# Eight expert numbers loaded at the head of each turn of the experts loop, on TensorE

## The chip, the cores and the metric

The kernel runs on one core of a Trainium2 chip. Its time is device microseconds (us) of one execution. The engines have their own instruction streams and meet at semaphores: PE (TensorE) multiplies matrices, DVE (VectorE) and ACT (ScalarE) work element by element, POOL (GpSimd) here mostly starts indirect transfers, and SP (SyncE) starts the ordinary ones. Each engine has a sequencer that reads its stream in order: it handles register instructions, waits and branches itself and hands matmuls and the like on to the engine proper. In the trace the sequencer's own instructions carry a q behind the engine's name (SPq, and PEldq for PE).

## The reference, cut to what matters

A small vision tower with 21,632 tokens (128 images, 13 x 13 patches) of width 128: a patch embedding, a hashed attention, and a block with attention and a mixture of eight experts. The change lies in the experts only. What they compute, cut:

```python
t = h.reshape(b * s, d)
probs = jax.nn.softmax(t @ gate_W + gate_b, axis=-1)
idx = jnp.argmax(probs, axis=-1)
gw = jnp.max(probs, axis=-1)
hid = jax.nn.gelu(jnp.einsum('nd,edf->enf', t, W1) + b1[:, None, :])
out_all = jnp.einsum('enf,efd->end', hid, W2) + b2[:, None, :]
onehot = jax.nn.one_hot(idx, E, dtype=t.dtype)
out = jnp.einsum('ne,end->nd', onehot, out_all)
out = out * gw[:, None]
```

One expert per token counts, so the kernel sorts the tokens by expert and runs each tile of 128 tokens through its one expert.

## The kernel before, in words

Four stages follow one another: patch_tokens, lsh_attention, ffn_attention and experts. The last one, `experts`, first computes for each of 176 slots (tiles of 128 sorted tokens, padded per expert) two numbers that lie in SBUF: `tile_expert` (0 to 7) and `tile_row` (where the tile's rows begin in the sorted array in HBM). Since they are data, an engine that needs one loads it into a register with `value_load`; the program calls that instruction TENSOR_LOAD, and two or three register instructions go with it (an address, a bounds computation and a check, SEQ_ASSERT).

For each tile s five engines work as a pipeline:

- SP, `load` (L1775 to L1783): loads both numbers, then starts the transfer of the expert's first weights w1 (L1780) and of the tile's rows xs (L1783), six tiles ahead. There are eight buffers of each, so tile s waits for tile s - 8 to be done with them (semaphores h and ys).
- PE, three pieces: `turn_rows` transposes the rows (L1817, tile moe_x; it waits for the transfer), `first` makes the hidden layer (L1825, four f32 matmuls that the trace shows as eight, tile moe_h; it waits for moe_xt, and for DVE to have emptied moe_h two tiles earlier, semaphore pre), and `second` makes the output (L1834, tile moe_y; it waits for the GELU). The second weights w2 of all experts lie in SBUF, and `second` picks its expert's by a register. `expert_of` (L1807) loads that register.
- ACT: `features` copies the transposed rows out of PSUM (moe_xt, L1859), `gelu` (L1865, moe_hid).
- DVE: `hidden` adds the first bias (L1884, moe_pre), `result` adds the second, scales and adds the residual (L1892, L1894, L1897: moe_ids, moe_sums, moe_ys). It loads its own copy of the expert number, also at L1807.
- POOL: writes the tile's rows to their places in the output (L1797).

The order on each engine is written out by hand. On PE, step s is `first(s + 2)`, `turn_rows(s + 3)`, `second(s)`. `tiles` (L1668) lays out the 176 steps: eight unrolled, then a loop of 20 turns of eight steps, then eight unrolled. c is the step's place in its turn. `loaded` is a dictionary that lives while the program is written: `expert_of` emits a load only for a c that isn't in it, and `step` empties it at c == 0.

Of the kernel before, what the change touches and what calls it, by code (L numbers as in the profile page):

```python
# [39 lines left out]
BODY = 8  # L40
# [9 lines left out]
def after(eng, sem, value):  # L50

    if isinstance(value, int) and value <= 0:
        return
    eng.wait_ge(sem, value)  # L54
# [33 lines left out]
class Names:  # L88
# [5 lines left out]
    def sem(self, name):  # L94
        if name not in self.sems:
            self.sems[name] = self.ctx.enter_context(self.nc.semaphore(f"{self.stage}_{name}"))
        return self.sems[name]
# [1570 lines left out]
def tiles(eng, step):  # L1668

    for s in range(BODY):  # L1670
        step(s, s, 0)
    with eng.Fori(0, SLOTS // BODY - 2) as it:  # L1672
        for c in range(BODY):
            step(it * BODY + (c + BODY), c, it + 1)
    for s in range(SLOTS - BODY, SLOTS):
        step(s, s % BODY, s // BODY)


def experts(nc, ident, sorted_dram, out, run, lanes_in, cols_in, w1_dram, weights):
# [5 lines left out]
    with ExitStack() as ctx:  # L1685
# [22 lines left out]
        with nc.Block() as block:  # L1708
            @block.sync
            def _(sp):  # L1710
                sp.dma_start(lanes[:], lanes_in).then_inc(sem("const"), 16)
                sp.dma_start(col[:], cols_in).then_inc(sem("const"), 16)
                sp.wait_ge(sem("zeros"), 1)
                sp.dma_start(sorted_dram[ZERO_ROW:ZERO_ROW + 128, :], zeros[:]).then_inc(sem("none"), 16)
                sp.wait_ge(sem("none"), 16)
# [53 lines left out]
        def has(s):  # L1769

            return not isinstance(s, int) or 0 <= s < SLOTS

        with nc.Block() as block:
# [30 lines left out]
            def expert_of(eng, loaded, s, c):  # L1804

                if c not in loaded:
                    loaded[c] = eng.value_load(tile_expert[0:1, bass.ds(s, 1)], min_val=0, max_val=NE - 1)  # L1807
                return loaded[c]

            @block.tensor  # L1810
            def _(pe):
                loaded = {}

                def turn_rows(s, k, turn):
                    pe.wait_ge(sem(f"load{k}"), 16 * (turn + 1))
                    after(pe, sem("xt"), s - 1)
                    nc.tensor.transpose(ps_x[k % 2][:, 0:128], xs[k][:, 0:E], ident[:]).then_inc(sem("xT"), 1)  # L1817

                def first(s, k, turn):
                    p = k % 2  # L1820
                    pe.wait_ge(sem(f"w1{k}"), 16 * (turn + 1))
                    pe.wait_ge(sem("xt"), s + 1)
                    after(pe, sem("pre"), s - 1)
                    for f in range(FC):
                        last = nc.tensor.matmul(ps_h[p][:, f * 128:(f + 1) * 128], w1[k][:, f * 128:(f + 1) * 128],  # L1825
                                                xt[p][:], start=True, stop=True)
                    last.then_inc(sem("h"), 1)

                def second(s, p, c):
                    e = expert_of(pe, loaded, s, c)  # L1830
                    pe.wait_ge(sem("gelu"), s + 1)
                    after(pe, sem("sums"), s - 1)
                    for f in range(FC):
                        last = nc.tensor.matmul(ps_y[p][:, 0:E], hid[p][:, f, :],  # L1834
                                                w2_sb[:, bass.ds(e * (FC * E) + f * E, E)], start=f == 0,
                                                stop=f == FC - 1)
                    last.then_inc(sem("y"), 1)

                def step(s, c, turn):
                    if c == 0:  # L1840
                        loaded.clear()
                    if has(s + 2):
                        first(s + 2, (c + 2) % BODY, turn + (c + 2) // BODY)
                    if has(s + 3):
                        turn_rows(s + 3, (c + 3) % BODY, turn + (c + 3) // BODY)
                    second(s, c % 2, c)
                turn_rows(0, 0, 0)
                turn_rows(1, 1, 0)
                first(0, 0, 0)
                turn_rows(2, 2, 0)  # L1850
                first(1, 1, 0)
                tiles(pe, step)

            @block.scalar
# [173 lines left out]
```

## Time and profile before

| what | value |
|---|---|
| median of 3 runs | 3137.6 us (3134.38 to 3139.08) |
| the profiled execution's own time | 3156.22 us |
| its span, first to last instruction | 3154.4 us |
| PE busy over the span | 2672.4 us (85%) |
| DVE, ACT, POOL busy | 1980.4, 1615.1, 1712.4 us |
| mean granted TensorE clock | 0.948 |

The clock is given as a share of 2.4 GHz; it has two levels, 1 and 0.5 (1.2 GHz), so a mean in between says how much of a stretch passed at each. The experts stage is the last 470 us or so of the span. In the rows below, times in front are us from the start of the span. "x8" behind a row says that eight instructions are merged in it, and "[0.34 <-issue]" that the engine stood idle for 0.34 us before it and that the profile shows no releaser. A chain of waits is followed back from the last instruction of a stretch: at each step to what released it, or to the instruction ahead of it on its engine.

### The profile page before, as it was taken

The page shows a single profiled execution, that of the slowest core. Times are in us where ns is not written, and L with a number is a line of the kernel's source. Part 1 is how long each engine was busy: PE and PEld are TensorE (multiplying, and loading weights), DVE is VectorE, ACT ScalarE, POOL GpSimd, SP SyncE. Part 2 cuts the span into 40 slices and gives each one's busy share as a digit, 9 for nine tenths or more (in the row PEclk, how much of TensorE's full clock was granted, in tenths as well). Part 3 has the DMA queues.
Part 4 walks back from the last instruction along what each step waited for, and adds up shares of the span by engine and source line. Part 5 has one row for each costly group of instructions (what it writes and reads, how often), then busy time and mean ns, then how long its engine had stood idle before and what let it go on. Part 6 is the DMA issues. An engine that isn't in the chain of part 4 may idle for free. (4 is left out here: it accounts for less than half of the span.)

```text
span 3154.4 us, 91707 instructions
## 1 busy us (share of the span) xinstructions
PE 2672.4 (85%) x33498; PEld 1761.3 (56%) x33499; DVE 1980.4 (63%) x3887; ACT 1615.1 (51%) x2641; POOL 1712.4 (54%) x2925
## 2 busy tenths in 40 slices
PE   4996888887878878765999999999999992888887
PEld 2553444444444445443566666666666661777776
DVE  6994676767777777652456666656665653455554
ACT  3554666656666666551555555555555540444443
POOL 5884677677777767661244444444444455333333
PEclk9997999999999999985999999999999995999999
DMA  6312454444545544440111111111211111555554
GB/s 269 124 68 61 144 149 145 147 142 144 150 148 150 145 148 138 146 140 21 29 51 57 57 57 57 56 57 56 90 56 57 57 54 57 175 177 180 176 180 139
DMA packets 218013, 351.29 MB, mean 111 GB/s; under 512 B 65456, under 2 KB 122928, under 8 KB 216496
## 3 DMA queue, kind: packets, MB, share of 16 engines
q1 hardware_dynamic: 200256, 296.83, 31.5%
q0 software_dynamic: 15232, 37.98, 3.3%
q10 hardware_dynamic: 2160, 11.45, 0.9%
q8 instruction: 249, 4.08, 0.6%
q14 instruction: 116, 0.95, 0.1%
HBM read 299.40 MB, written 46.57 MB: 110 GB/s over the span
## 5 line engine op out<-in xcount | busy, mean ns | idle before, releaser
L943 POOL TENSOR_TENSOR lsh_scr<-lsh_scr,lsh_nmb 128x507 f32<-128x507 f32 x512 | 583.5, 1172 | 286.2 <-DMA lsh_nmb<-maxima 283.3
L1465 DVE TENSOR_REDUCE att_nmx<-att_s 128x6 f32<-128x1014 f32 x256 | 310.7, 1214 | 277.6 <-PE att_s L1202 277.4
L762 ACT ACTIVATE lsh_scr<-lsh_scr 128x1014 f32<-128x1014 f32 x256 | 267.9, 1047 | 363.5 <-POOL lsh_scr L943 363.1
L1371 ACT ACTIVATE att_prob<-att_s 128x1014 f32<-128x1014 f32 x256 | 260.0, 1016 | 194.4 <-PE att_s L1202 193.2
L1640 POOL DMA_INDIRECT t_sorted<-att_rows,att_dest x192 | 190.1, 990 | 287.5 <-DVE att_dest L1568 240.5
L1797 POOL DMA_INDIRECT out<-moe_ys,moe_ids x176 | 169.6, 964 | 299.4 <-DVE moe_ys L1897 294.7
L844 DVE SCALAR_TENSOR_TENSOR lsh_scr<-lsh_fac,lsh_s 128x2028 f32<-128x2028 bf16 x128 | 287.8, 2249 | 64.5 <-PE lsh_s L629 64.3
L852 DVE TENSOR_REDUCE lsh_nm<-lsh_scr 128x12 f32<-128x2028 f32 x128 | 290.3, 2268 | 4.4
L778 ACT ACTIVATE lsh_fac<-lsh_s,lsh_col 128x2028 bf16<-128x2028 f32 x128 | 249.6, 1950 | 68.0 <-PE lsh_s L629 66.4
L1834 PE MATMUL moe_y<-hT,moe_hid 128*128 x1408 | 202.5, 287 | 41.3 <-issue 36.1
L231 PE MATMUL tok_pst<-tok_xg,tok_w 128*128 128x384 f32 (+1 forms) x520 | 193.0, 527 | 42.2 <-DMA tok_w<-in_wtok 29.3
L1197 PE MATMUL att_s<-att_kp,att_qp 32*128 32x169 f32 x2048 | 219.7, 332 | 8.0 <-ACT att_kp L1420 4.3
L1197 PE MATMUL att_s<-att_qp,att_kp 32*128 32x169 f32 x2048 | 217.1, 330 | 0.5 <-issue 0.5
L1834 PEld LDWEIGHTS moe_y<-hT,moe_hid 128*128 128x128 f32 x1408 | 170.4, 191 | 77.7 <-issue 75.8
L1884 DVE TENSOR_TENSOR moe_pre<-moe_h,hT 128x512 f32<-128x512 f32 x176 | 121.7, 692 | 138.8 <-PE moe_h L1825 136.7
L1825 PE MATMUL moe_h<-moe_xt,moe_w 128*128 128x128 f32 x1408 | 196.1, 283 | 10.9 <-DVE moe_pre L1884 8.9
L1617 POOL TENSOR_TENSOR att_nwt<-att_rstd 128x16 f32<-128x16 f32 x213 | 45.8, 215 | 263.6 <-DVE att_rstd L1498 252.5
L1825 PEld LDWEIGHTS moe_h<-moe_xt,moe_w 128*128 128x128 f32 x1408 | 172.1, 193 | 25.6 <-issue 20.5
L1197 PEld LDWEIGHTS att_s<-att_kp,att_qp 32*128 32x128 f32 x2048 | 153.2, 187 | 50.5 <-issue 43.6
L1859 ACT ACTIVATE moe_xt<-moe_x,moe_col 128x128 f32<-128x128 f32 x176 | 80.5, 457 | 193.3 <-PE moe_x L1817 193.3
L231 PEld LDWEIGHTS tok_pst<-tok_xg,tok_w 128*128 128x128 f32 x520 | 96.6, 193 | 137.2 <-issue 71.0
L1197 PEld LDWEIGHTS att_s<-att_qp,att_kp 32*128 32x128 f32 x2048 | 151.0, 185 | 32.6 <-issue 29.4
(261 smaller groups left out, 6444.0 us busy)
## 6 DMA issues: line engine op xcount, KB each, us to landing
lsh_nmb<-maxima SPq DMA_DIRECT2D x128, 676.0 KB, 4.3
moe_w<-in_w SPq DMA_DIRECT2D x176, 256.0 KB, 3.0
lsh_nmb<-maxima SPq DMA_DIRECT2D x256, 169.0 KB, 4.8
moe_xs<-t_sorted SPq DMA_DIRECT2D x176, 129.0 KB, 2.9
att_rb<-reciprocals SPq DMA_DIRECT2D x64, 338.0 KB
tok_blk<-in_xblk SPq DMA_DIRECT2D x14, 896.0 KB, 4.6
hT<-in_ximg ACTq DMA_DIRECT2D x8, 1352.0 KB, 17.4
tok_pat<-in_xpatch SPq DMA_DIRECT2D x13, 832.0 KB, 6.2
```

The source lines that it names most:

```text
L231: last = nc.tensor.matmul(acc, w_sb[:, s, :], xg[g % NX][:, s, 0:m * IMG], start=s == 0, stop=s == SRC - 1)
L762: fn(p[:, 2 * x:2 * x + 2, :], p[:, 2 * x:2 * x + 2, :], ACT.Exp, scale=scale).then_inc(sem("exp"), 1)
L778: fn(fac[:], ps_s[:, :, 0:3 * T], ACT.Relu, bias=col[:, 3:4], scale=2.0).then_inc(sem("fe"), 1)
L844: nc.vector.scalar_tensor_tensor(scr[s.mod(1, 2)][im][:], fac[:], 30.0, ps_s[:, :, 0:3 * T], ALU.add, ALU.mult).then_inc(sem("stt"), 1)
L852: nc.vector.tensor_reduce(nm[im][:, :, 0:4].rearrange("p x j -> p j x"), scr[s.mod(1, 2)][im][:, :, :].rearrange("p j (x t) -> p j x t", t ...
L943: nc.gpsimd.tensor_tensor(v, v, nmb[im][:, :, j, :], ALU.add).then_inc(sem("sub"), 1)
L1197: mm(ps_s[:, j, g * T:(g + 1) * T], w[at, g, im, 0:128], x[at, g, im, 0:T], start=True, stop=True)
L1371: fn(prob[im][:, j:j + 2, :], ps_s[:, j:j + 2, 0:3 * T], ACT.Exp, scale=scale).then_inc(sem("exp"), 1)
L1465: nc.vector.tensor_reduce(nmx[im][:, :, 32 * j + D:32 * j + D + 33:32].rearrange("p x j -> p j x"), ps_s[:, j:j + 2, 0:3 * T].rearrange("p ...
L1640: nc.gpsimd.indirect_dma_start(sorted_dram[:, :], bass.IndirectOffsetOnAxis(ap=dest[p][:, c:c + 1], axis=0), rows[p][:, c, :], None).then_ ...
L1825: last = nc.tensor.matmul(ps_h[p][:, f * 128:(f + 1) * 128], w1[k][:, f * 128:(f + 1) * 128], xt[p][:], start=True, stop=True)
L1834: last = nc.tensor.matmul(ps_y[p][:, 0:E], hid[p][:, f, :], w2_sb[:, bass.ds(e * (FC * E) + f * E, E)], start=f == 0, stop=f == FC - 1)
```

## The change

PE's `step` loads the expert numbers of all eight tiles of a turn at its head, at c == 0, into eight registers; `second` then finds its register in `loaded` and emits no load.

```diff
                 def step(s, c, turn):
                     if c == 0:
                         loaded.clear()
+                        for k in range(BODY):
+                            expert_of(pe, loaded, s + k, k)
                     if has(s + 2):
                         first(s + 2, (c + 2) % BODY, turn + (c + 2) // BODY)
```

The number of loads stays 176. PE's stream in the loop body, where a turn begins, before; L1807 is the load, and one of these groups stands in each of the eight steps:

```order
L1672 UNCONDITIONAL_BRANCH
L1672 ISA
L1822 ISA
L54 REGISTER_ALU
L1825 MATMUL moe_h<-moe_xt,moe_w 128x128 x4
L54 REGISTER_ALU
L1817 MATMUL moe_x<-ident,moe_xs 128x128
L1807 ISA
L1807 TENSOR_LOAD moe_tile_expert
L1807 ISA x2
L54 REGISTER_ALU
L1834 ISA
```

The load stands behind the first layer's matmuls and the transpose, and ahead of the second layer's.

The same place on PE after the change; the pair of L1807 rows stands eight times in a row (left out in the middle), the last with two register instructions instead of three:

```order
L1672 UNCONDITIONAL_BRANCH
L1672 ISA
L1807 TENSOR_LOAD moe_tile_expert
L1807 ISA x3
...
L1807 TENSOR_LOAD moe_tile_expert
L1807 ISA x2
L1821 ISA
L1825 MATMUL moe_h<-moe_xt,moe_w 128x128 x4
L1817 MATMUL moe_x<-ident,moe_xs 128x128
L54 REGISTER_ALU
L1834 ISA
```

All eight loads moved ahead of the turn's first matmul; between the transpose and the second layer none is left, in this step or in the seven that follow. DVE's, SP's, ACT's and POOL's streams hold the same instructions as before.

## Rows read from the trace of the kernel before

**Rows 1.** Chain of waits that ended at 2885 us, from 2860: shares by line.

```profile
by line: issue 26.7%; SPq L1777 20.4%; SPq L1778 19.0%; SPq L1780 16.2%; SPq L1783 16.1%; SPq L54 1.2%; SPq L85 0.7%; SPq L1672 0.6%
```

**Rows 2.** Busy time by stretch: PE, PEld, DVE, ACT, POOL (xcount), clock, DMA share, GB/s.

```profile
2900.00:3000.00 100.00, 89.13 (x662) 76.77 (x661) 54.74 (x157) 42.41 (x78) 36.79 (x40) 1.00 0.58 179
```

**Rows 3.** Waits from 2720 to 3120 us: us in total, times, longest.

```profile
PE moe_y L1834 <- issue: 33.8, 97, 0.6
...
PEld moe_x L1817 <- DMA moe_xs<-t_sorted: 0.9, 1, 0.9
```

**Rows 4.** Timeline, SP and PE's weight loads (start, us); line L1783's landing time.

```profile
2908.14 0.33 SPq L1783 DMA_DIRECT2D moe_xs<-t_sorted  x1
...
2911.15 0.15 PEld L1817 LDWEIGHTS moe_x<-ident,moe_xs 128*128 128x128 f32 x1
...
DMA to landing us min/median/max: 2.6/2.9/3.1
```

**Rows 5.** Chain of waits, SP's pieces in one tile and the next (start, us).

```profile
2874.96 0.27 SPq L1777
...
2875.59 0.28 SPq L1778
...
2876.38 0.33 SPq L1780
...
2878.83 0.33 SPq L1780
```

**Rows 6.** Lines L1807, L54, 2902.6 to 2904: ns min/median/max, first to last start.

```profile
L1807 PEldq FUSED_REGOPS  x2: 42/96/151, 2903.1 to 2903.5; - x2
...
L54 PEldq EVENT_SEMAPHORE  x3: 51/51/51, 2902.6 to 2903.8; - x3
```

**Rows 7.** Line L1807 from 2740 to 3120 us, PE's loads.

```profile
L1807 PEldq TENSOR_LOAD <-moe_tile_expert x148: 297/311/532, 2740.4 to 3119.9; - x148
```

**Rows 8.** Line L1672 at a turn's end, and the timeline there, PE.

```profile
L1672 PEldq FUSED_REGOPS  x1: 50/50/50, 2752.3 to 2752.3; - x1
...
2752.64 1.04 PE L1825 MATMUL moe_h<-moe_xt,moe_w 128*128 128x128 f32 x7
```

**Rows 9.** Timeline, PE's weight loads of two tiles early in the stage.

```profile
2703.20 0.97 PEld L1834 LDWEIGHTS moe_y<-hT,moe_hid 128*128 128x128 f32 x8
...
2705.22 0.97 PEld L1834 LDWEIGHTS moe_y<-hT,moe_hid 128*128 128x128 f32 x8
...
2706.53 0.30 PEld L1825 LDWEIGHTS moe_h<-moe_xt,moe_w 128*128 128x128 f32 x2 [0.34 <-issue]
```

**Rows 10.** Timeline, PE in the attention stage, after a pause and without; clock of 1183:1187.

```profile
1183.17 1.16 PE L712 MATMUL lsh_g<-lsh_sqr,lsh_mean_w 128*128 128x338 f32 x2 [3.12 <-ACT lsh_vr L805]
...
1184.97 2.34 PE L720 MATMUL lsh_g<-lsh_osb,lsh_sel 128*128 128x338 f32 x4
...
1199.66 0.81 PE L712 MATMUL lsh_g<-lsh_sqr,lsh_mean_w 128*128 128x338 f32 x2 [0.50 <-ACT lsh_vr L805]
...
1200.82 1.41 PE L720 MATMUL lsh_g<-lsh_osb,lsh_sel 128*128 128x338 f32 x4
...
1183.00:1187.00 4.00, 3.83 (x14) 2.03 (x14) 0.74 (x2) 3.44 (x4) 3.06 (x14) 0.57 0.28 67
```

**Rows 11.** Timeline, PE: second layer of tiles 0, 8, 168 and 175.

```profile
2693.89 1.15 PE L1834 MATMUL moe_y<-hT,moe_hid 128*128 x8 [0.27 <-ACT moe_hid L1865]
...
2712.93 1.15 PE L1834 MATMUL moe_y<-hT,moe_hid 128*128 x8
...
3125.57 1.15 PE L1834 MATMUL moe_y<-hT,moe_hid 128*128 x8
...
3143.39 1.15 PE L1834 MATMUL moe_y<-hT,moe_hid 128*128 x8 [0.67 <-ACT moe_hid L1865]
```

**Rows 12.** Timeline, PE waiting for rows of a tile, the stage's last transfers.

```profile
3131.92 0.33 PE L1817 MATMUL moe_x<-ident,moe_xs 128*128 128x128 f32 x1 [1.21 <-DMA moe_xs<-t_sorted]
3132.78 1.15 PE L1834 MATMUL moe_y<-hT,moe_hid 128*128 x8 [0.53 <-issue]
```

## The prediction

> **What bounds the kernel now.** I read the chain of waits first, then the busy table of the same stretch, the waits, and at last single rows of the timeline. In the page's chain SP's sequencer stands far ahead of any engine, all of it in the experts stage. Asked in the middle of the loop, the chain consists of SP alone: its two register loads (L1777, L1778), its two transfer starts (L1780, L1783) and the short steps between them [rows 1]. No semaphore holds it: SP works its instructions off one after another. PE is busy for 89% of that stretch at full clock [rows 2], which looks like a bound and isn't quite. The waits list hardly any time in which PE waits for a transfer [rows 3], but that is because the engine still has matmuls queued while its sequencer waits: a tile's rows are ordered at 2908.14, land some 2.9 us later, at 2911.04, and the transpose's weight load begins at 2911.15 [rows 4]. So SP sets the pace and PE follows each landing. PE's own register load then shows as the "issue" idle ahead of moe_y, 33.8 us over 97 times [rows 3]: it comes after the landing, but it costs nothing, since PE's next work can't start before SP's next transfer lands.
>
> The pace: tile 8's second layer starts at 2712.93 and tile 168's at 3125.57 [rows 11], 412.64 us for 20 turns, 20.63 us per turn of eight tiles.
>
> **What PE could do by itself.** Early in the stage, with six tiles loaded ahead, PE runs faster. Two tiles follow at 2703.20 and 2705.22, 2.02 us apart, with no gap; after every second tile `first` waits 0.34 us [rows 9] for DVE to empty moe_h. A turn of such work is 8 x 2.02 + 3 x 0.34 = 17.2 us (the fourth wait falls into the head of the next turn). So PE has 20.63 - 17.2 = 3.4 us per turn to spare under SP's pace. That slack is the cover of the whole change.
>
> **What the change takes away.** Seven of eight loads no longer stand between the transpose and the second layer. Worth under SP's pace: nothing, as said. At the very end, where the last transfers have landed, one 0.53 us gap ahead of moe_y goes [rows 12].
>
> **What it adds.** All eight loads stand at the head, with everything of the turn queued behind them on PE: `first`, the transposes, `second`. DVE (moe_h), ACT (moe_x) and through them POOL and, by its buffers, SP wait for these.
>
> One load on PE's sequencer: its first register instruction starts at 2903.1 and the next instruction that isn't the load's starts at 2903.8 [rows 6], so 0.7 us; I take 0.72. From below: SP's two successive loads start 0.63 us apart [rows 5], 0.27 of it the load itself. From above: PE's longest load took 532 ns instead of the median 311 [rows 7], which would make 0.94. The nearest row is PE's own. SP's pair also shows that a second load does not start under the first: 0.28 behind 0.27, with the check in between. Eight loads: 8 x 0.72 = 5.8 us.
>
> What of it lies beside other work: at a turn's end PE's sequencer is barely ahead of the engine. It leaves the branch at 2752.35, and the next turn's first matmul starts 0.3 us later, at 2752.64 [rows 8]: no queue of matmuls is left that would cover more. So nearly all of the 5.8 us is idle time of the engine; I take 5.9, with the instruction (L1821) that follows the loads.
>
> In that pause everything else drains, so the turn's first tiles are ready at once, and SP fills its free buffers: transfers are then no limit. But 17.2 + 5.9 = 23.1 us is more than SP's 20.63. PE becomes the bound.
>
> **The clock.** In the attention stage PE pauses 3.12 us ahead of L712; then L712 takes 1.16 us and L720 2.34, against 0.81 and 1.41 behind a pause of 0.50, and the granted clock of 1183 to 1187 is 0.57, mostly the 1.2 GHz level [rows 10]. The loss: from L712's start to L720's 1.80 us against 1.16, plus 2.34 - 1.41, together 1.57 us. I charge 1.6 us per turn, since a pause of 5.9 us is nearly twice as long. From below it costs 0 (PE's short gaps in the loop leave the clock at 1.00 [rows 2]), from above perhaps 3.2, were the low level to last twice as long.
>
> The Trainium skill, TensorE: Matmul & The Clock Gate, HAM oscillation, describes the same pattern: bursts with long pauses between them start cold each time, and the transition is paid in every round. By it the 1.6 us recurs in all turns; without it the turn stays 23.1 us. The rows of the attention stage side with it.
>
> **The sum, on the profiled execution.** A turn becomes 17.2 + 5.9 + 1.6 = 24.7 us, 4.07 more than 20.63. Start: the head stands ahead of `first(2)`; unrolled, with no address to compute, a load is about 0.05 us shorter (the shorter of its two register instructions took 42 ns [rows 6]), 8 x 0.67 = 5.4 us, and tile 0 is that much later. Tiles 0 to 8 took 19.04 us [rows 11] and would take 24.7: 5.4 + 5.7 = 11.1. Twenty turns: 20 x 4.07 = 81.4. The last seven tiles took 17.82 us [rows 11]; with all rows landed early they would take 7 x 2.15 = 15.1: -2.7. The last head is unrolled: -0.4. Sum: 11.1 + 81.4 - 2.7 - 0.4 = +89 us, 3156.2 + 89 = 3245 for a profiled execution. The median of the runs lies 18.6 us below the profiled execution; carried over, 3137.6 + 89 = 3227 us.
>
> **Rivals.**
>
> 1. The clock does not fall, or only in some turns. For it: the work between two pauses is dense, and before the change the stretch from 2900 stays at 1.00 with its gaps [rows 2]. Against it: the attention stage [rows 10]. Then a turn is 23.1, 2.47 more: 20 x 2.47 + (5.4 + 23.1 - 19.0) - 3.1 = +56, 3193 us.
>
> 2. The loads of a group overlap: PE's sequencer starts the next load before the first returns. For it: nothing in PE's trace shows two loads in succession. Against it: SP's pair [rows 5], which runs one behind the other. A head below 3.4 us (0.43 us per load) fits under SP's pace, if the clock holds; below 1.8 us it fits even if it falls. Then the change does nothing: 3138 us.
>
> The Trainium skill, DMA: Bandwidth & Descriptors, Latency and other measured facts, gives a floor of about 600 ns for a tensor_load and says that the compiler unrolls four-fold to amortize it. An estimate by that page: two rounds of four, 1.2 us per head, and no change of the time; in series it would be 4.8 us. The trace's 0.31 us lies below that floor already, and its pair on SP is not amortized.
>
> 3. The other side, faster: the head fits under SP's pace as in rival 2, and in seven of eight tiles PE's load no longer falls together with SP's. SP's tile takes 2.45 us where its load is short [rows 5]; eight of these are 19.6 us, with some 0.3 for the loop's branch about 0.7 below 20.63, over 20 turns -14 us: 3124 us. It decides from a head below 1.8 us. Against it: DVE loads at L1807 too and goes on colliding with SP.
>
> 4. Worse than forecast: loads in a row, or the low clock, last longer. With 0.94 per load (+1.8 per turn) or the low level for twice as long (+1.6), 21 turns add 34 to 38 us: about 3263.
>
> **How the numbers follow.** Chances: forecast 0.62 (own range 3200 to 3250, from loads of 0.63 to 0.80 us and a clock loss of 1.2 to 1.9), rival 1 0.18, rival 2 0.10, rival 3 0.03, rival 4 0.07. The range leaves out rivals 2 and 3 below and most of rival 4 above, and takes in rival 1 with somewhat shorter loads (0.63 instead of 0.72, -0.7 per turn, about -15 us and a little more): 3170 to 3252. About 0.2% (6.3 us) is what the runs can tell from no change. Slower: forecast, rivals 1 and 4, 0.87. Within 0.2%: most of rival 2, 0.09. Faster: rival 3 and a little of rival 2, 0.04.
>
> **What would show it.** In the trace of the changed kernel: eight TENSOR_LOADs of PE, 0.7 us apart, at the head of each turn; one idle stretch of PE of about 6 us there and none for "issue" ahead of moe_y elsewhere; turns of 24.7 us between two such heads; a granted clock of about 0.93 over the loop instead of 1.00 (3.2 of 24.7 us at half), with matmuls of the first tile behind a head at twice their duration; and a chain that runs through PE's sequencer and DVE instead of SP, with SP waiting for ys. Loads 0.4 us apart or less, turns of 20.6 us, or a clock of 1.00 would each break one step; a time within 6 us of 3138 would break the main one, that PE's head can't hide under SP's pace.

## The result and the profile after

The changed kernel takes 3245.86 us (median of 6 runs, 3236.64 to 3248.18) against 3138.34 (6 runs, 3134.04 to 3147.75): 1.0331 times the kernel before, 95% interval [1.0316, 1.0346]. That is +107.5 us; forecast were +89 (3227 us) and a range of 3170 to 3252 us. Run once more, again beside the kernel before, it took 1.0342 times as long [1.0316, 1.0368].

The profiled execution took 3245.48 us, its span is 3243.6. Part 1 of the page shows PE at 83% instead of 85%; what changed stands in the clock and in the chain. From the page of the changed kernel, PE's clock in 40 slices and the chain that ended last:

```profile
PEclk9997999999999999968999999999999958888888
...
PE 8%; issue 4%; DVE 3%; DVEq 2%; SPq 0%; DMA 0%; POOL 0%; ACT 0%; POOLq 0%
```

The last seven slices are the experts stage: 8 tenths of full clock, and SP's sequencer, 10% of the span in the chain before, is gone from it. The same inside the loop, as shares by line with one of the chain's pieces, for a stretch that ends at 2935 us, and the busy table of 2900 to 3000 us (columns as in [rows 2]):

```profile
by line: issue 25.0%; PE moe_h L1825 24.0%; PE moe_y L1834 18.3%; DVE moe_pre L1886 12.6%; DVEq L1807 10.6%; DVE moe_sums L1896 5.4%; PE moe_x L1817 2.4%; DVEq L1886 1.3%; DVE moe_ys L1899 1.2%; DVEq L1896 1.1%; DVEq L1884 0.7%; DVEq L1672 
...
2909.31 3.04 issue
...
2900.00:3000.00 100.00, 73.00 (x529) 70.37 (x530) 42.55 (x124) 33.32 (x63) 30.24 (x32) 0.86 0.46 143
```

Where [rows 1] had SP alone, there is now the chain of PE and DVE, and a quarter of it "issue". PE is busy 73.00 us of 100, not 89.13, at a clock of 0.86, not 1.00 [rows 2]. More than half of the "issue" is the heads, one piece of 2.7 to 3.0 us at each. In the piece shown, DVE's moe_pre, which PE's next matmul also waits for, is done at 2909.31; PE starts 3.04 us later, so its loads came last. How much of the pause's first half DVE's own work at the turn's edge would have cost without a head on PE is not shown. PE's loads at one head (ns min/median/max, first to last start), and the timeline around it and around the head before:

```profile
L1807 PEldq TENSOR_LOAD <-moe_tile_expert x8: 298/303/315, 2906.2 to 2911.5; - x8
...
2886.59 2.04 PE L1825 MATMUL moe_h<-moe_xt,moe_w 128*128 128x128 f32 x8 [5.61 <-issue]
...
2900.08 1.13 PE L1825 MATMUL moe_h<-moe_xt,moe_w 128*128 128x128 f32 x8 [0.33 <-DVE moe_pre L1886]
...
2904.57 1.13 PE L1825 MATMUL moe_h<-moe_xt,moe_w 128*128 128x128 f32 x8 [0.37 <-DVE moe_pre L1886]
...
2905.65 1.06 PE L1834 MATMUL moe_y<-hT,moe_hid 128*128 x8
2912.35 2.05 PE L1825 MATMUL moe_h<-moe_xt,moe_w 128*128 128x128 f32 x8 [5.64 <-issue]
2914.19 0.42 PE L1817 MATMUL moe_x<-ident,moe_xs 128*128 128x128 f32 x1
2914.40 1.88 PE L1834 MATMUL moe_y<-hT,moe_hid 128*128 x8
2916.11 1.06 PE L1825 MATMUL moe_h<-moe_xt,moe_w 128*128 128x128 f32 x8
```

Eight loads start between 2906.2 and 2911.5, (2911.5 - 2906.2) / 7 = 0.76 us apart, though each takes 0.30. PE stands still for 5.6 us, and the eight matmuls behind the pause take 2.05 us, twice the 1.06 of the same line at 2916.11. SP, which nothing held up before, now waits for the buffers of xs (semaphore ys), as was forecast:

```profile
2911.44 0.34 SPq L1780 DMA_DIRECT2D moe_w<-in_w  x1
2917.29 0.33 SPq L1783 DMA_DIRECT2D moe_xs<-t_sorted  x1
```

The two starts lie 5.85 us apart here, and 0.57 at the next tile.

The sum can be redone on rows. SP's first transfer of the stage, before and after, and the second layer of tiles 0, 8, 168 and 175 after (before: [rows 11]):

```profile
2682.82 0.36 SPq L1780 DMA_DIRECT2D moe_w<-in_w  x1
```

```profile
2670.99 0.36 SPq L1780 DMA_DIRECT2D moe_w<-in_w  x1
...
2686.80 1.91 PE L1834 MATMUL moe_y<-hT,moe_hid 128*128 x8
...
2712.13 1.92 PE L1834 MATMUL moe_y<-hT,moe_hid 128*128 x8
...
3217.11 1.91 PE L1834 MATMUL moe_y<-hT,moe_hid 128*128 x8
...
3232.66 1.15 PE L1834 MATMUL moe_y<-hT,moe_hid 128*128 x8 [0.72 <-ACT moe_hid L1867]
```

From the first transfer to tile 175: 561.67 us against 460.57, +101.1. A turn takes (3217.11 - 2712.13) / 20 = 25.25 us. That the two profiled executions differ by only 89 us in all is chance: the unchanged stages ahead of this one ended 11.8 us earlier in the second (2670.99 against 2682.82).

| term | forecast | measured |
|---|---|---|
| start, to tile 0 | +5.4 | 15.81 - 11.07 = +4.7 |
| tiles 0 to 8 | +5.7 | 25.33 - 19.04 = +6.3 |
| 20 turns | 20 x 4.07 = +81.4 | 20 x 4.62 = +92.3 |
| last seven tiles and last head | -3.1 | 15.55 - 17.82 = -2.3 |
| sum | +89 | +101 |

### The profile page after: what moved, and what is told of

It reads as the page before. It is cut to its first block and busy times, and to the rows that moved or that the text cites. A ratio compares the mean times of both kernels' runs of the same rounds, so it can differ in the third digit from the quotient of the medians.

```text
span 3243.6 us, 91607 instructions
## 1 busy us (share of the span) xinstructions
PE 2682.7 (83%) x33498; PEld 1807.9 (56%) x33499; DVE 1972.7 (61%) x3887; ACT 1612.1 (50%) x2641; POOL 1713.1 (53%) x2925
## 5 line engine op out<-in xcount | busy, mean ns | idle before, releaser
L1825 PE MATMUL moe_h<-moe_xt,moe_w 128*128 128x128 f32 x1408 | 227.1, 312 | 144.5 <-issue 122.3
L1825 PEld LDWEIGHTS moe_h<-moe_xt,moe_w 128*128 128x128 f32 x1408 | 200.1, 219 | 160.2 <-issue 159.0
L1834 PEld LDWEIGHTS moe_y<-hT,moe_hid 128*128 128x128 f32 x1408 | 190.4, 210 | 2.0 <-issue 2.0
```

Source lines behind the costliest of these rows:

```text
L1834: last = nc.tensor.matmul(ps_y[p][:, 0:E], hid[p][:, f, :], w2_sb[:, bass.ds(e * (FC * E) + f * E, E)], start=f == 0, stop=f == FC - 1)
```

## The experiments

Each ran beside the kernel before on the same chip; ratios are to that. Turns are worked out as above, from the second layers of tiles 8 and 168.

**Is the kernel before bound by SP, and are its PE loads free?** One load a turn instead of eight:

```diff
                 def second(s, p, c):
-                    e = expert_of(pe, loaded, s, c)
+                    e = expert_of(pe, loaded, s, 0)
```

> The kernel before with one expert number per turn on PE instead of eight: the first tile's number, at its old place, serves all eight tiles (it leaves out the choice of w2 for seven of eight tiles). Theory (SP sets the pace of the kernel before, and the loads between transpose and second layer lie under the wait for its transfers): turns stay at 20.6 us, 3138 us within 6. Rival (the 33.8 us of issue idle ahead of moe_y are on the path): about 3104 us.

Measured: 3134.09 us, 0.9956 [0.994, 0.9973], 14 us less; turns of 20.22 us. And the same number of loads, one place earlier:

```diff
+                    expert_of(pe, loaded, s, c)
                     if has(s + 3):
                         turn_rows(s + 3, (c + 3) % BODY, turn + (c + 3) // BODY)
                     second(s, c % 2, c)
```

> The kernel before with PE's load of tile s moved by one place, ahead of the transpose and so ahead of the wait for the transfer, still one per tile. Theory (SP sets the pace): 3138 us within 6, issue idle ahead of moe_y nearly gone. Rival (the idle is on the path): 3104 to 3110 us.

Measured: 3140.28 us, 0.9969 [0.9955, 0.9984], 8 us less; turns of 20.20 us. Neither expectation holds to the number: both gain more than 6 us, but far less than the 28 to 34 us of the rival. The waits from 2720 to 3120 us, first with one load a turn, then with the load ahead of the transpose (us in total, times, longest):

```profile
PEld moe_x L1817 <- DMA moe_xs<-t_sorted: 36.8, 90, 0.7
PE moe_x L1817 <- DMA moe_xs<-t_sorted: 24.3, 80, 0.5
...
PE moe_y L1834 <- issue: 13.2, 20, 0.7
```

```profile
PEld moe_x L1817 <- DMA moe_xs<-t_sorted: 38.4, 96, 0.8
PE moe_x L1817 <- DMA moe_xs<-t_sorted: 19.2, 66, 0.6
```

In the kernel before, the weight load (PEld) had this wait once, for 0.9 us [rows 3], and the matmul (PE) once, for 0.7. PE's "issue" idle ahead of moe_y falls from 33.8 us to 13.2 with one load a turn, and is not in the list at all with the load ahead of the transpose. In its place PE waits 24.3 and 19.2 us for the transfer: it had been waiting for SP all along. The small gain has another source. SP's load at L1777 from 2740 to 3080 us, in the kernel before and with PE's load ahead of the transpose:

```profile
L1777 SPq TENSOR_LOAD <-moe_tile_expert x132: 263/275/507, 2740.4 to 3078.3; - x132
```

```profile
L1777 SPq TENSOR_LOAD <-moe_tile_expert x135: 263/269/279, 2740.1 to 3078.4; - x135
```

Before, some of SP's loads took up to 507 ns; with PE's load ahead of the transpose none takes over 279, with as many loads as ever. The mean of these loads falls from 326 ns to 269, and to 275 with one load a turn. That is 0.4 to 0.5 us over eight tiles, the whole of the 0.4 us by which the turns shrink, as SP is held by no semaphore in any of the three kernels (its longest gap between two instructions is 0.23 us, at the loop's branch).

Why SP's loads were longer is not shown. In the kernel before each of the 132 overlaps a load of PE or DVE in time, with PE's load moved 119 of 135 overlap none, so that loads of several engines might slow each other down. But the 16 that still overlap one of DVE's take 271 ns in the mean, and with one load a turn nine that overlap none take 303 to 448.

**SP with less to do.** SP's load of the expert number is gone:

```diff
                 def load(s, k):
-                    e = sp.value_load(tile_expert[0:1, bass.ds(s, 1)], min_val=0, max_val=NE - 1)
                     row = sp.value_load(tile_row[0:1, bass.ds(s, 1)], min_val=0, max_val=ZERO_ROW)
                     after(sp, sem("h"), s - (BODY - 1))
-                    sp.dma_start(w1[k][:], w1_dram[:, bass.ds(e * FF, FF)]).then_inc(sem(f"w1{k}"), 16)
+                    sp.dma_start(w1[k][:], w1_dram[:, 0:FF]).then_inc(sem(f"w1{k}"), 16)
```

> The kernel before with SP's load of the expert number taken away: SP always transfers expert 0's w1 (it leaves out the choice of w1), 0.63 us less on SP per tile. Theory (SP is the bound, the chain of PE and DVE is next): turns fall from 20.6 to about 17.8 us (four pairs of 4.46), 3138 - 21 x 2.8 = about 3079 us, with SP waiting for ys. Rival (PE, busy for 89%, is the bound): 3138 us.

Measured: 3111.24 us, 0.9881 [0.9865, 0.9898], 37 us less; turns of 19.11 us. SP was the bound, and the rival falls. But the next chain is slower than 17.8 us a turn. Its pieces at the end of one turn and in the next (start, us):

```profile
2874.96 0.09 DVEq L1672
2875.09 0.32 DVEq L1806
2875.44 0.19 DVEq L1806
2876.02 0.70 DVE moe_pre L1883
...
2881.81 1.13 PE moe_h L1824 x8
2882.94 0.11 PE moe_x L1816
2883.05 1.06 PE moe_y L1833 x8
2884.25 0.30 DVE moe_sums L1893
2884.68 0.43 DVEq L1806
2885.15 0.19 DVEq L1806
2885.70 0.70 DVE moe_pre L1883
2886.41 0.14 issue
2886.54 1.13 PE moe_h L1824 x8
```

A pair of tiles takes 2886.54 - 2881.81 = 4.73 us here, with DVE's own load of the expert number (L1806, about 1 us from its start to moe_pre) in the middle; and at the turn's end DVE's loop branch and one more load are added. The pair of 4.46 and the turn's edge had both been taken too lightly.

The same edit in the changed kernel:

> The changed kernel with SP's load of the expert number taken away, as in the run before it (leaves out the choice of w1). Theory (in the changed kernel PE's head and clock set the turn, SP has time to spare): no change, 3246 us within 8. Rival (SP still matters, as it must refill the buffers in each turn): 20 us less or more.

Measured: 3254.52 us, 1.0334 [1.0311, 1.0357], the changed kernel's own ratio (1.0331); turns of 25.56 us. Worth 37 us before the change, SP's load is worth nothing after it: the bound has moved to PE.

**The clock.** A matmul that nobody reads behind each of the first seven loads:

```diff
                         for k in range(BODY):
                             expert_of(pe, loaded, s + k, k)
+                            if k < BODY - 1:
+                                nc.tensor.matmul(ps_w[:, 0:320], ident[:], w2_sb[:, 0:320], start=True, stop=True)
```

> The changed kernel with a matmul that nobody reads (128x320, f32) behind each of the first seven loads of a head, so that PE is busy during the head and the loads take the same time. Theory (1.8 us of each 25.3 us turn are lost to the low clock behind the pause): turns of 23.5 us at a granted clock of 1.00, 3246 - 22 x 1.8 = 3207 us. Rival (the pause alone costs it all, the slow matmuls lie beside DVE's work): 3246 us.

Measured: 3197.97 us, 1.0211 [1.0187, 1.0235]; turns of 23.43 us. Busy table of 2920 to 3120 us and the timeline at a head, where L1846 is the added matmul:

```profile
2920.00:3120.00 200.00, 186.99 (x1298) 153.37 (x1295) 95.13 (x279) 74.63 (x139) 67.50 (x70) 1.00 0.48 159
...
2910.47 3.88 PE L1846 MATMUL moe_w<-hT,ident 128*128 128x320 f32 x10 [0.23 <-issue]
2914.53 1.13 PE L1826 MATMUL moe_h<-moe_xt,moe_w 128*128 128x128 f32 x8 [0.18 <-issue]
```

More matmuls, and the kernel is faster than the changed one by 1.2 to 1.3 points, close to the forecast (a ratio of about 1.022): the clock stays at 1.00, moe_h behind the head takes 1.13 us instead of 2.05, and a turn is 25.25 - 23.43 = 1.82 us shorter. That is 40 us over 22 turns. The clock's share is a little more, since the added matmuls lengthen the head: between the last matmul ahead of it and moe_h behind it lie 5.89 us (mean of 20 turns), and 5.66 in the changed kernel. So the low clock costs 1.82 + 0.23 = 2.05 us a turn; the rest of the loss is the head as such.

**Two heads of four.**

```diff
-                        for k in range(BODY):
-                            expert_of(pe, loaded, s + k, k)
+                    if c % 4 == 0:
+                        for k in range(4):
+                            expert_of(pe, loaded, s + k, c + k)
```

> The changed kernel with two heads of four loads per turn, at c == 0 and c == 4, instead of one of eight. Theory (a load costs 0.75 us of PE wherever it stands in a group with nothing to cover it; the clock falls only behind long pauses): two pauses of about 3 us, 17.2 - 0.3 + 6.2 = 23.1 us per turn and between none and two clock losses of 0.8 to 1.8, so 23.1 to 25.5, 3198 to 3250 us. Rival (half a group fits into PE's slack of 3.4 us under SP's pace): 3138 us.

Measured: 3183.2 us, 1.0177 [1.0152, 1.0203]; turns of 23.00 us, just below the expected band. Timeline behind two heads:

```profile
2909.27 1.13 PE L1825 MATMUL moe_h<-moe_xt,moe_w 128*128 128x128 f32 x8 [2.17 <-issue]
...
2920.44 1.37 PE L1825 MATMUL moe_h<-moe_xt,moe_w 128*128 128x128 f32 x8 [2.59 <-issue]
2921.61 0.42 PE L1817 MATMUL moe_x<-ident,moe_xs 128*128 128x128 f32 x1
2921.82 1.91 PE L1834 MATMUL moe_y<-hT,moe_hid 128*128 x8
```

The pauses are 2.2 and 2.6 us, not 3, since each head starts while PE still has matmuls queued; that cover is had twice a turn. In these rows the clock fell behind the second pause and not behind the first. Over the loop's 20 turns some of the next matmuls ran at the low level behind 10 of the 20 longer pauses (2.56 to 2.62 us) and behind 5 of the 20 shorter ones (2.08 to 2.24): the same pause came out both ways, so its length alone did not decide. The rival (a half group fits under SP's pace) falls.

**Sixteen loads.**

```diff
                             expert_of(pe, loaded, s + k, k)
+                            pe.value_load(tile_expert[0:1, bass.ds(s + k, 1)], min_val=0, max_val=NE - 1)
```

> The changed kernel with each number loaded twice at the head, sixteen loads. Theory (loads of a group run one behind the other, 0.75 us each in the loop, 0.65 unrolled, with nothing to hide them): 20 x 6.0 + 2 x 5.2 = 130 us more, 3376 us. Rival (loads overlap, or the head's cost is the pause's start and the clock): under 40 us more.

Measured: 3355.14 us, 1.0719 [1.069, 1.0749], some 3.8 points above the changed kernel; turns of 30.71 us, 5.46 more. Timeline behind a head:

```profile
2928.39 2.05 PE L1825 MATMUL moe_h<-moe_xt,moe_w 128*128 128x128 f32 x8 [10.81 <-issue]
```

The pause nearly doubles (10.81 against 5.64), 0.65 us for each load more; loads don't overlap. The expected 0.75 holds for the first load of a number, which computes an address (0.75 us to the next load's start); the second of the same number takes 0.64.

**Towards a faster kernel.** ACT starts w1's transfers, and PE's load stands ahead of the transpose as above (SP's part shrinks as in the edit above; the lines moved to ACT):

```diff
+                def weights_in(s, k):
+                    e = act.value_load(tile_expert[0:1, bass.ds(s, 1)], min_val=0, max_val=NE - 1)
+                    after(act, sem("h"), s - (BODY - 1))
+                    act.dma_start(w1[k][:], w1_dram[:, bass.ds(e * FF, FF)]).then_inc(sem(f"w1{k}"), 16)
```

> The kernel before with w1's transfers started by ACT (its own load of the expert number, at the end of each step) instead of SP, and PE's load ahead of the transpose. SP then has one load and one transfer per tile, about 1.3 us. Theory: the chain of PE and DVE sets the pace, four pairs of 4.46 = 17.8 us per turn, about 3079 us. Rival (ACT's sequencer, with 0.6 us of load and 0.5 of transfer start per tile, delays the GELU): between 3079 and 3160 us.

Measured: 3098.42 us, 0.99 [0.988, 0.992], 34 us less; turns of 19.13 us, as with SP's load taken away, and not the expected 17.8, for the same reason as there. The time lies in the rival's range, but not by the rival's mechanism: from 2860 to 2890 us, PE, DVE and the latter's load are the chain, and ACT does not show in it:

```profile
by line: PE moe_h L1821 22.6%; PE moe_y L1830 21.0%; DVE moe_pre L1890 14.2%; DVEq L1803 13.5%; issue 12.9%; DVE moe_sums L1900 7.0%; PE moe_x L1813 2.2%; DVEq L1890 1.6%; DVEq L1900 1.4%; DVE moe_ys L1903 1.3%; DVEq L1888 0.9%; DVEq L54 0.
```

With DVE's load ahead of its wait for moe_y:

```diff
                     if has(s + 1):
                         hidden(s + 1, (c + 1) % 2, c + 1)
+                    expert_of(dve, loaded, s, c)
+                    if c < BODY - 1 and has(s + 2):
+                        expert_of(dve, loaded, s + 2, c + 2)
                     result(s, c, turn)
```

> The run with w1's transfers started by ACT, and in addition DVE's load of the next expert number ahead of its wait for moe_y instead of behind it, in seven of eight tiles. Theory (with SP relieved, the pair of tiles runs moe_y, moe_sums, DVE's load of about 0.85 us, moe_pre, moe_h, and the load is on that path): pairs fall from 4.6 us towards PE's dense 4.04, turns from 19.1 to about 16.8 us, 3098 - 21 x 2.3 = about 3050 us. Rival (PE's own work and the semaphores between the engines set the pair, the load lies beside them): 3098 us within 8.

Measured: 3076.73 us, 0.984 [0.9808, 0.9872], 53 us less than the kernel before; turns of 18.18 us. The chain from 2840 to 2870 us:

```profile
by line: PE moe_y L1830 32.6%; PE moe_h L1821 28.7%; issue 9.8%; DVEq L1803 7.5%; DVE moe_pre L1890 4.9%; PE moe_x L1813 3.8%; DVE moe_sums L1900 3.0%; ACTq L1854 2.2%; ACT moe_hid L1867 2.1%; ACTq L1856 1.4%; DVEq L1672 0.9%; DVEq L1890 0.
```

PE's matmuls are now 61% of it and DVE's load 7.5%, but the turn is not at 16.8 us: DVE's loads at the turn's edge and ACT's load (ACTq L1854) are still in it. The expected gain over the run before was 48 us, about 19 came. This is the fastest kernel of the study.

The changed kernel beside it:

> The changed kernel once more, on this call's chip, as the measure for the runs on other chips: 1.033 times the kernel before.

Measured: 3237.04 us, 1.0342 [1.0316, 1.0368].

## Why the prediction was right, and by what it was off

- **SP bounds the kernel before, PE's loads there cost nothing.** Right as to the bound: with one load a turn the idle turns into a wait for the transfer, and SP's load alone is worth 37 us. "Worth under SP's pace: nothing" was not exact: 8 to 14 us hang on PE's loads, as these runs show, through the length of SP's own. Rival 3 had that mechanism and its size (14 us), but tied to a head that fits under SP's pace. It does not show in the changed kernel, where SP no longer counts.
- **PE's own turn, 17.2 us.** Mis-sized: a pair without PE's loads takes 4.46 to 4.49 us (2904.57 - 2900.08), not 2 x 2.02 + 0.34 = 4.38. PE's own rows beside [rows 9] would have given it: L1825 starts at 2702.10 and, two tiles later, at 2706.56, 4.46 us apart. Over three pairs +0.3 us a turn.
- **The head, 5.9 us.** A little too long. Each load is 0.76 us instead of 0.72, so the head takes 6.1 from its first load (2906.2) to moe_h (2912.35), but PE's queued matmuls run on to 2906.71 and cover 0.5 of it. The pause is 5.66 us, mean of 20 turns.
- **The clock, 1.6 us.** Right in kind, short in size: 2.05 us a turn, of which the run with the head kept busy gave back 1.82. Rival 1 falls, and rival 4's 3.2 is not reached. The Trainium skill's rule (TensorE: Matmul & The Clock Gate, HAM oscillation), that a burst behind a long pause starts cold in each round, agrees with 0.86 in the loop, where moe_h behind each of the 20 heads took 2.04 to 2.05 us, and with 1.00 when the pause was filled.
- **The sum.** +0.55 a turn is about +0.3 from the pair's wait, -0.24 from the head and +0.45 from the clock; over 20 turns it makes most of the difference between +89 and +101. That head and clock were off in opposite ways is luck. The clock forecast for the loop, 0.93, missed for another reason: 0.86 means 2 x 0.14 x 25.25 = 7 us a turn at the low level, but in the turn shown only some 3.8 of them (2912.35 to 2916.11) fall on matmuls, and about 4.1 in the mean (twice the loss of 2.05). The rest lies in the pause (granted clock 0.73 from 2906.7 to 2912.35), where it costs nothing.
- **The step from the profiled execution to the median.** "18.6 us below, carried over" failed: the changed kernel's profiled execution (3245.48) equals its median (3245.86). The kernel before's profiled execution was a long one, and 11.8 us of that lay in unchanged stages. The median moved by 107.5 us where the stage of these two executions moved by 101; the 6 us between them may be a long stage in that one execution, which no second trace of the kernel before shows.
- **Rival 2** (loads overlap) falls by the spacing of 0.76 us at the head and by the sixteen loads. The estimate by the Trainium skill (DMA: Bandwidth & Descriptors, Latency and other measured facts) of two rounds per head does not fit either: a load took 0.30 us, below the floor of about 600 ns, eight of them ran in series, and grouping them amortized nothing. The measurement decides.

## What to carry to other kernels

A register load holds its engine's sequencer, and all that stands behind it in the stream, for its whole length (0.64 to 0.76 us here), while matmuls handed on before go on running; loads gathered in one place run one behind the other, so gather them only where the engine has that much work queued. Put each instead, as single load, just ahead of a wait that is there anyway: here that cost nothing and even helped. And before moving work off an engine that is 89% busy, look for the one whose sequencer never waits: taking w1's load and transfers off SP, with PE's load moved as above, was worth 1%.

## What the runs showed of the hardware that was not expected

The same register load of SP took 263 to 507 ns, mean 326, in the kernel before, and 263 to 279, mean 269, once PE's loads fell at another time; the cause is open. Pauses of one length, 2.6 us, had different effects on the clock: behind 10 of 20 the matmuls ran at the low level, behind the other 10 they did not. And filler matmuls made a kernel faster: 1.0211 instead of 1.0342 times the kernel before.
